# Strassen's seven block products in one stage of a two-layer hypergraph convolution

### What does this kernel compute?

```
h = relu(layer_norm(x))                                  # [8, 1024, 256]
def hypergraph_conv(x, adj, W, b):
    H = (adj != 0).astype(x.dtype)
    w = adj.reshape(N, -1)[:, :C]                        # adj's first row
    Dn = 1 / einsum('nce,ne->nc', H, w)                  # 0 where the sum is 0
    Be = 1 / H.sum(axis=1)
    m = Be[:, :, None] * einsum('nce,nch->neh', H, x @ W^T)
    return Dn[:, :, None] * einsum('nce,neh->nch', H, m) + b
h1 = relu(hypergraph_conv(h, adj, W1, b1))
h1 = layer_norm(h1) * gamma + beta
out = x + h + hypergraph_conv(h1, adj, W2, b2)
```

### What was edited?

Six of the eight batches (those with offset 2 to 7) take stage B by Strassen's scheme: H and the edge means are each cut into 2 x 2 blocks, seven block products replace eight, and their operands and results are sums of blocks. The sums of incidence blocks are formed on VectorE in 16-bit words that hold two 8-bit values each, with 2^-6 in place of 1 in those batches. The edge means of these batches are kept in 32 bits (`tf`); ScalarE and VectorE split seven operands, and VectorE adds up the products. Stage F of the first six batches multiplies the HI and LO parts in two matmuls of 256 columns each instead of one of 512. The mean and the squares of z's layer norm are summed by ScalarE's activations for these batches, no longer by VectorE. Degrees and incidence tiles of VectorE and the turned loads of SyncE's queue are placed in other stages. The middle entry of W1's operands becomes the difference of its two halves, which GpSimd and ScalarE form once.

```diff
+SMALL_ONE = 2.0 ** -6
+NEGATIVE = 17
...
+        tf = edge[:, :, :, :].rearrange("p t k d -> p t (k d)").bitcast(F32)
+        ts_ring = pt[:, :, :, :].rearrange("p d k c -> p (d k) c").bitcast(F32)\
+            .rearrange("p s (t c) -> p s t c", c=P)
+        junk = xf[:, :, :].rearrange("p s o -> p (s o)").bitcast(BF16)
+        save_21 = pt[:, 0, :, C // 2:C].bitcast(F32)
+        save_12 = pt[:, 1, :, 0:C // 2].bitcast(F32)
+        middle = pt[:, 0, :, 0:C // 2].bitcast(F32)
...
+            def seven_products(b):
+                def product(k, moving, at):
+                    pe.wait_ge(tk_ready, b.late(OPERANDS, k + 1))
+                    for m in range(T // 2):
+                        for part in (HI, LO):
+                            last = nc.tensor.matmul(bank("B", b, at), tk[:, k, part, m, :],
+                                                    moving[:, :, m // 2, :, m % 2],
+                                                    start=(m == 0 and part == HI),
+                                                    stop=(m == T // 2 - 1 and part == LO))
+                    last.then_inc(m_done, 1)
+                for q in range(QUARTERS):
+                    pe.wait_ge(inc_t_ready[q], b.count(16, 16))
+                pe.wait_ge(xf_ready, b.next(-1).count(T, 4))
+                product(LEFT_21, quarter(b, 1, 1), AT_Y12)
+                pe.wait_ge(hs_step, b.late(H_STEPS, 1))
+                product(LEFT_DIAG, h_sum(DIAG), AT_Y21)
+                product(RIGHT_12, quarter(b, 0, 0), AT_V1)
+                pe.wait_ge(hs_step, b.late(H_STEPS, 4))
+                product(LEFT_12, h_sum(DOWN), AT_V2)
+                pe.wait_ge(hs_step, b.late(H_STEPS, 5))
+                pe.wait_ge(mid_step, b.late(MIDDLE, 1))
+                product(LEFT_1, h_sum(ROW_2), AT_Y21)
+                product(RIGHT_2, h_sum(ROW_1), AT_Y12)
+                pe.wait_ge(hs_step, b.late(H_STEPS, 6))
+                pe.wait_ge(mid_step, b.late(MIDDLE, 2))
+                product(RIGHT_21, h_sum(UP), AT_V1)
...
-                        if b.offset < PAIRED:
-                            last = nc.tensor.matmul(acc[:, :], nodes(b, ct, et), edge[:, et, :, :],
-                                                    start=(et == 0), stop=(et == T - 1))
-                            continue
...
-                    stage_b(Batch(0, n + 1))
+                    seven_products(Batch(0, n + 1))
...
+            def operand_hi(b, k):
+                if k in (LEFT_1, RIGHT_2):
+                    act.wait_ge(tf_ready, b.late(T, T if k == RIGHT_2 else T // 2))
+                    source = edge_block(*((0, 0) if k == LEFT_1 else (1, 1)))
+                else:
+                    act.wait_ge(ts_ready, b.late(5, (LEFT_12, LEFT_21, LEFT_DIAG, RIGHT_12, RIGHT_21).index(k) + 1))
+                    source = t_sum(k)
+                if k == LEFT_1:
+                    wait_reuse(act, m_done, b.late(OPERANDS, 0))
+                copy(tk[:, k, HI, :, :], source).then_inc(tk_hi, 1)
+            def seven_hi(b, j):
+                dt, half, scale = ((1, 1, 1), (0, 1, -1), (1, 0, 1), (0, 0, 1))[j]
+                act.wait_ge(mid_step, b.late(MIDDLE, j + 3))
+                copy(pt[:, dt, HI, BANK * half:BANK * (half + 1)], bank("B", b, j),
+                     scale=scale * PT_SCALE / SMALL_ONE).then_inc(pt_hi, 1)
...
+                act.wait_ge(m_done, b.late(OPERANDS, 1))
+                act.wait_ge(tk_ready, b.late(OPERANDS, OPERANDS))
+                copy(save_21, halves(bank("B", b, AT_Y12))).then_inc(saved, 1)
+                act.wait_ge(m_done, b.late(OPERANDS, 3))
+                copy(save_12, halves(bank("B", b, AT_V1))).then_inc(saved, 1)
...
+            def z_relu_sum(b, t):
+                act.wait_ge(c_drained, b.count(T, t + 1))
+                nc.scalar.activation(z[:, t, :], z[:, t, :], ACT.Relu,
+                                     accum_out=z_sum[:, t:t + 1]).then_inc(z_relu, 1)
+            def z_mean_half(b, half):
+                ts = slice(T // 2 * half, T // 2 * (half + 1))
+                act.wait_ge(z_relu, b.count(T, ts.stop))
+                copy(z_mean[:, ts], z_sum[:, ts], scale=-1.0 / DH).then_inc(mean_done, 1)
+            def z_square_tile(b, t):
+                if t % (T // 2) == 0:
+                    act.wait_ge(mean_done, b.count(2, t // (T // 2) - 1))
+                act.wait_ge(z_stat, b.count(T, t))
+                nc.scalar.activation(z_junk[:, :], z[:, t, :], ACT.Square, bias=z_mean[:, t:t + 1],
+                                     accum_out=z_square[:, t:t + 1]).then_inc(z_stat, 1)
...
+                    for t in range(T // 2):
+                        z_relu_sum(b, t)
+                    z_mean_half(b, 0)
+                    for t in range(T // 2, T):
+                        z_relu_sum(b, t)
+                        z_square_tile(b, t - T // 2)
+                    z_mean_half(b, 1)
+                    for t in range(T // 2, T):
+                        z_square_tile(b, t)
+                    act.wait_ge(z_stat, b.count(T, T))
+                    nc.scalar.activation(z_ln[:, 1, :], z_square[:, :], ACT.Sqrt, bias=eps[:, :],
+                                         scale=1.0 / DH).then_inc(z_step, 2)
...
-                    t1_hi_part(b, et)
+                    act.wait_ge(be_step, b.count(4, 2 * (et // (T // 2)) + 2))
+                    copy(tf[:, et, :], bank("A", b, et)[:, 0:DIN],
+                         scale=be[:, b.slot, et:et + 1]).then_inc(tf_ready, 1)
+                    if et == T // 2 - 1:
+                        operand_hi(b, LEFT_1)
+                        operand_hi(b, LEFT_12)
...
+            def operand_sum(b, k):
+                if k == LEFT_12:
+                    dve.wait_ge(tf_ready, b.late(T, T // 2))
+                    dve.wait_ge(c_done, b.count(T, 0))
+                    a, c, op = (0, 0), (0, 1), ALU.add
+                elif k == LEFT_21:
+                    dve.wait_ge(tf_ready, b.late(T, T))
+                    a, c, op = (1, 0), (0, 0), ALU.subtract
+                elif k == LEFT_DIAG:
+                    a, c, op = (0, 0), (1, 1), ALU.add
+                elif k == RIGHT_12:
+                    a, c, op = (0, 1), (1, 1), ALU.subtract
+                else:
+                    dve.wait_ge(tk_ready, b.late(OPERANDS, LEFT_12 + 1))
+                    a, c, op = (1, 0), (1, 1), ALU.add
+                V.tensor_tensor(t_sum(k), edge_block(*a), edge_block(*c), op).then_inc(ts_ready, 1)
+            def operand_lo(b, k):
+                dve.wait_ge(tk_hi, b.late(OPERANDS, k + 1))
+                source = edge_block(0, 0) if k == LEFT_1 else edge_block(1, 1) if k == RIGHT_2 else t_sum(k)
+                V.tensor_tensor(tk[:, k, LO, :, :], source, tk[:, k, HI, :, :], ALU.subtract).then_inc(tk_ready, 1)
+            def diagonal_sum(b):
+                for q in range(QUARTERS):
+                    dve.wait_ge(inc_t_ready[q], b.count(16, 16))
+                wait_reuse(dve, m_done, b.late(OPERANDS, 0))
+                V.tensor_tensor(words(h_sum(DIAG)), words(quarter(b, 0, 0)), words(quarter(b, 1, 1)),
+                                ALU.add).then_inc(hs_step, 1)
+            def negated(b, i, half):
+                V.tensor_scalar(words(h_sum(i)), words(quarter(b, half, half)), NEGATIVE, None,
+                                ALU.mult).then_inc(hs_step, 1)
+            def difference(b, i, half):
+                dve.wait_ge(hs_step, b.late(H_STEPS, 3))
+                V.tensor_tensor(words(h_sum(i)), words(h_sum(i)), words(quarter(b, 1 - half, half)),
+                                ALU.bitwise_xor).then_inc(hs_step, 1)
+            def row_sums(b):
+                both = hs[:, ROW_1:ROW_2 + 1, :, :, :, :].rearrange("p i t k c s -> p (i t) k c s")
+                V.tensor_tensor(words(both), words(inc_t[:, b.slot, :, 0:2, :, :]),
+                                words(inc_t[:, b.slot, :, 2:4, :, :]), ALU.add).then_inc(hs_step, 1)
+            def middle_sum(b, step):
+                first = halves(bank("B", b, AT_Y21))
+                if step == 1:
+                    dve.wait_ge(saved, b.late(2, 1))
+                    dve.wait_ge(m_done, b.late(OPERANDS, 2))
+                    V.scalar_tensor_tensor(out=middle, in0=first, scalar=1.0, in1=save_21,
+                                           op0=ALU.mult, op1=ALU.add).then_inc(mid_step, 1)
+                else:
+                    dve.wait_ge(saved, b.late(2, 2))
+                    dve.wait_ge(mid_step, b.late(MIDDLE, 1))
+                    V.tensor_tensor(middle, middle, save_12, ALU.add).then_inc(mid_step, 1)
+            def last_sum(b, j):
+                at = halves(bank("B", b, j))
+                dve.wait_ge(m_done, b.late(OPERANDS, j + 4))
+                if j == 0:
+                    dve.wait_ge(mid_step, b.late(MIDDLE, 2))
+                V.scalar_tensor_tensor(out=at, in0=at, scalar=1.0, in1=(middle, save_21, save_12, middle)[j],
```

(162 more changed lines are left out.)

150 lines of the change are left out of this document (95 added, 55 removed).

### Where does the old version spend its time?

One profiled execution on the slowest core, in us unless ns is written; L12 is line 12 of the kernel. 1 busy time (PEld: TensorE's weight loads), 2 busy tenths in 40 slices (PEclk: granted clock), 3 DMA queues, 4 the chain that ended last, 5 costly groups with the idle time before them and its releaser, 6 DMA issues.

```text
span 631.9 us, 11398 instructions
## 1 busy us (share of the span) xinstructions
PE 625.3 (99%) x4482; PEld 431.9 (68%) x4482; DVE 491.9 (78%) x1189; ACT 293.2 (46%) x541; POOL 112.2 (18%) x142
## 2 busy tenths in 40 slices
PE   8999999999999999999999999999999999999998
PEld 4657577478574876648675586756858468586887
DVE  6799968996689786897869967889678996289632
ACT  4567654553636336363353644436453463225620
POOL 0105329130400304004040041201231021000000
PEclk9999999999999999999999999999999999999999
DMA  8971791069300892109911199002970047000701
GB/s 336 306 216 34 175 325 35 1 156 282 163 34 1 193 301 108 34 0 230 330 42 34 33 219 349 1 33 72 214 315 15 21 103 165 1 1 2 200 2 66
DMA packets 113444, 81.35 MB, mean 129 GB/s; under 512 B 102128, under 2 KB 102768, under 8 KB 108400
## 3 DMA queue, kind: packets, MB, share of 16 engines
q1 hardware_dynamic: 113392, 80.64, 44.5%
HBM read 47.07 MB, written 8.39 MB: 88 GB/s over the span
## 4 chain that ended last, share of the span: by engine, by line
PE 90%; DVE 7%; DMA 1%; ACT 1%; issue 0%; SPq 0%; DVEq 0%
PE acc L629 15%; PE acc L567 15%; PE acc L610 13%; PE acc L664 13%; PE acc L588 11%; PE acc L545 7%; PE acc L547 7%; PE acc L668 4%; PE acc L646 2%; DMA adj_in<-adj 1%; PE acc L482 1%; PE acc L484 1%; DVE incidence L967 1%; DVE edge_means L1135 1%; DVE z L1042 1%; DVE stat L1047 1%
## 5 line engine op out<-in xcount | busy, mean ns | idle before, releaser
L705 ACT ACTIVATE edge_means<-acc,edge_inverse 128x256 f16<-128x256 f32 x128 | 55.2, 473 | 116.7 <-PE acc L629 70.2
L567 PE MATMUL acc<-incidence_t,edge_means 128*128 128x512 fp8e4 x448 | 98.0, 379 | 1.1 <-DVE edge_means L1135 1.1
L629 PE MATMUL acc<-xw_split,incidence 128*128 128x256 f16 x896 | 99.0, 273 | 0.0
L545 PE MATMUL acc<-h_split,incidence 128*128 128x257 f16 x448 | 98.6, 273 | 0.0
L547 PE MATMUL acc<-h_split,incidence 128*128 128x256 f16 x448 | 98.6, 273 | 0.0
L629 PEld LDWEIGHTS acc<-xw_split,incidence 128*128 128x128 fp8e4 x896 | 87.6, 98 | 11.6 <-DVE xw_split L1078 0.2
L610 PE MATMUL acc<-w_split,z 128*128 128x256 f16 x768 | 85.3, 273 | 0.0
L425 POOL TENSOR_TENSOR residual<-x_in,b_row 128x256 f32<-128x256 f32 x48 | 39.8, 851 | 251.8 <-DMA out<-residual 251.8
L588 PE MATMUL acc<-w_split,pt_split 128*128 128x512 f16 x384 | 84.2, 379 | 0.0
L664 PE MATMUL acc<-edge_means,incidence_t 128*128 128x512 f16 x384 | 83.9, 379 | 0.0
L610 PEld LDWEIGHTS acc<-w_split,z 128*128 128x128 f16 x768 | 75.1, 98 | 9.1 <-issue 0.2
(11 more groups left out here) (101 smaller groups left out, 740.4 us busy)
## 6 DMA issues: line engine op xcount, KB each, us to landing
adj_in<-adj SPq DMA_DIRECT2D x32, 1024.0 KB, 10.3
out<-residual SPq DMA_DIRECT2D x32, 256.0 KB, 2.4
x_in<-x SPq DMA_DIRECT2D x7, 1024.0 KB, 5.4
edge_weights<-adj SPq DMA_DIRECT2D x7, 512.0 KB, 3.7
x_in<-x SPq DMA_DIRECT2D x2, 512.0 KB, 4.6
z<-w1t SPq DMA_DIRECT2D x1, 512.0 KB, 13.1
xw_split<-w2t SPq DMA_DIRECT2D x1, 512.0 KB, 14.1
incidence_t<-incidence SPq DMA_TRANSPOSE x32, 3.4
```

The costliest lines, as they stand in the source:

```text
L545: nc.tensor.matmul(acc[:, 0:ONE + 1], edges(b, ct, et), h0[:, ct, 0:ONE + 1], start=(ct == 0), stop=False)
L567: last = nc.tensor.matmul(acc[:, :], edge[:, et, part, P * dt:P * (dt + 1)], nodes(b, slice(4 * half, 4 * (half + 1)), et), start=(et == 0 ...
L629: last = nc.tensor.matmul(acc[:, 0:DOUT], edges(b, ct, et), xw[:, ct, part, :], start=(ct == 0 and part == HI), stop=(ct == T - 1 and part ...
L705: return nc.scalar.activation(o, i, ACT.Copy, **kw)
```

### How fast was the old version?

| what | value |
|---|---|
| time, median of 3 runs | 633.87 us |
| the profiled execution's own time / its span | 633.94 us / 631.9 us |
| TensorE (PE) busy | 625.3 us, 99% |
| VectorE (DVE) busy | 491.9 us, 78% |
| ScalarE (ACT) busy | 293.2 us, 46% |
| GpSimd (POOL) busy | 112.2 us, 18% |
| chain that ended last | PE 90%, DVE 7%, DMA 1%, ACT 1% |
| granted TensorE clock | 9 (90% or more) in all 40 slices |

### What was predicted before the run?

The prediction took TensorE to bound the kernel: 633.87 us less 9.9 us (10.5 us saved in stage B, 0.6 us back in stage F) gives 624.0 us; with about 2 us of stalls, 626.0 us, range 622.5 to 636.0 us.

### What happened to the run time?

The edit cost 1.8% of the run time.

The kernel after takes 645.79 us (median of 4 runs, 644.48 to 646.98) where the one before takes 633.89 us (median of 4 runs): a ratio of 1.0185, 95% interval 1.0172 to 1.0198. It became slower by about 12 us; the forecast was 626.0 us.

What follows compares the result with a forecast made beforehand.

Steps and rivals of the forecast that it cites:

- TensorE alone gives 624.0 us: Whole kernel: stage B saves 10.5 us over six batches, unpaired stage F returns 0.6 us, so 633.87 - 9.9 = 624.0 us.
- VectorE's busy time rises to 68.8 to 74.6 us in a round: VectorE, steady round: loses 13.1 us, gains 13.6 us of passes and 4.8 or 10.6 us of 16-bit incidence sums.
- the lower bound of 4.8 us: VectorE's 7,168 16-bit words of incidence sums in a round: 4.8 us at the incidence comparison's rate, 687 ns per 1,024.
- I expect small stalls before the fifth product and around stage D, about 2 us in all.: TensorE stalls before stage B's fifth product and around stage D, from VectorE's in-order work: about 2 us in all.
- The strongest way to the other side, a round of 78.5 us and 641 us in all: VectorE: slow 16-bit sums plus 4 us of ScalarE waits make rounds 1.2 us longer, 641 us; slower overall had 0.18.

### Why was the prediction wrong?

The main cause of the slowdown: the seven products save TensorE 1.73 us a round, but their sums and splits on VectorE, with the squares of z's layer norm on ScalarE, make a loop in which VectorE and ScalarE wait for each other and which needs 78.4 us a round where TensorE needs 74.9 us. VectorE works 66.3 us of it and waits 10.8 us for ScalarE; in a full round it no longer waits for TensorE at all (4.5 us before). TensorE stands still instead, ahead of stage D and at the start of B behind it. Two runs on either side show it. With the saved product multiplied anyway the kernel took 645.56 us, as long as without it (645.79 us). With 64 instead of 512 columns squared on ScalarE and VectorE's list of instructions untouched, the round was 74.90 us with TensorE busy throughout, and the kernel took 627.69 us.

Point by point:

- *TensorE alone gives 624.0 us.* Held for the rounds. Stage B went from 13.82 to 12.09 us (1.75 us forecast, 1.73 measured), unpaired stage F from 13.82 to 13.97 us (0.10 forecast, 0.15 measured). With fewer columns squared, six rounds took 435.4 us against 444.9 us before, the 9.6 us that this makes (9.9 us forecast). That kernel's 627.69 us lie above 624.0 us by the opening and the end.
- *VectorE's busy time rises to 68.8 to 74.6 us in a round.* Too high. It is 66.34 us, from 62.46 us. The round before was read 0.84 us too long, because the six stretches added up to 77.30 us where the round is 76.46 us. The 16-bit sums cost 4.3 us a round ((8.1 + 7.3 + 6.1 + 4.5) / 6), under the lower bound of 4.8 us.
- *"I expect small stalls before the fifth product and around stage D, about 2 us in all."* This step failed. It weighed VectorE's busy time against the length of the round and named its waits, but gave all stalls 2 us; the rounds lost 18.3 us. VectorE's waits for ScalarE are 10.8 us in a round: 3.1 us for the first high part of B's result, 2.6 us for the squares, up to 0.7 us before six of z's eight low parts, 1.3 us for the edge means, and smaller ones. Each is short and none looks like a bottleneck, but they lie on one loop from one round to the next, and 66.3 + 10.8 us is more than TensorE's 74.9 us. The place was partly right: five stages D started late, by 10.6 us together; before the fifth of the seven products, which waits for a bank that VectorE drains, TensorE paused for 0.1 us in three of six rounds.
- *What a stop costs beyond itself* was left out of the sum. Five stages D together with the start of B behind them took 6.7 us more than before; in the two longest the granted clock was at 0.86 on average. A lower clock wasn't needed for the loss: with the saved product multiplied anyway the clock was 1.00 throughout and the time the same.
- *The strongest way to the other side, a round of 78.5 us and 641 us in all*, named the right mechanism, VectorE's work with its waits for ScalarE. That its round met the measured 78.40 us was luck: it had VectorE's work at 74.6 us, by slow 16-bit sums that didn't come (66.34 us measured), and the waits at 4 us (10.8 us measured). Its 641 us counted from the round read too long; from 76.46 us such a round makes about 646 us.
- The opening and the end were not in the sum either. Up to the second stage D 2.75 us are lost. TensorE waits 2.5 us there (1.1 us before) for edge means that VectorE forms 0.9 us later than before, and the matmuls behind this stop, partly at half the clock, take 13.79 instead of 12.10 us. At the end the last stage D waits 1.0 us for a DMA. No run took these parts alone.

What tells the loop from its parts: moving the first half of the edge inverses ahead of the sums, so that stage D could start at once, left the time at 645.55 us and moved the stop into the middle of D. Leaving the incidence sums out for five of six batches, 4.5 us of VectorE a round, gave 634.76 us. Putting z's statistics back on VectorE gave 662.01 us: so beside the seven products the move to ScalarE paid. No run took the seven products back alone, or the new places of degrees, incidence tiles and turned loads; how the lengthening of the loop is shared among them stays open.

### What carries over to other kernels?

Before taking work from the engine that bounds, follow the in-order lists of the others once around a steady round, and add their waits for each other to their busy time; waits for the bounding engine are slack and stay out. The sum, not the busy share, has to stay under the bounding engine's new round. Here VectorE's sum was 62.5 + 6.6 = 69.1 us under TensorE's 76.5 us before, and 66.3 + 10.8 = 77.1 us over its 74.9 us after; with fewer columns squared it was 65.5 + 8.1 = 73.6 us, and TensorE never stopped in the round. The sum is a lower bound, as pauses that the profile's list of waits leaves out are not in it. A kernel in which the second engine stops waiting for the first (here 23.9 us of waits for stage A's counts, all but those of the opening, fell to nothing) has changed its bound, whatever the busy shares say. Two cheap tests settled it here: put the saved work back, and see whether the time moves; and shorten one wait of the loop on an engine that is half idle.

### What did the runs show of the hardware?

A stop of TensorE of 2.33 us ahead of stage D was followed by a stretch at 1.2 GHz, half of full speed. Three stretches of that stage D (the clock is the figure behind GpSimd's, 0.50 for 1.2 GHz):

```profile
305.00:307.00 2.00, 2.00 (x12) 1.40 (x10) 2.00 (x4) 0.69 (x2) 0.00 (x0) 0.50 0.97 393
307.00:309.00 2.00, 2.00 (x18) 1.72 (x17) 1.56 (x6) 0.69 (x2) 0.00 (x0) 0.89 1.05 442
309.00:311.00 2.00, 2.00 (x21) 1.80 (x19) 1.08 (x2) 1.55 (x5) 0.00 (x0) 1.00 0.96 406
```

It cost 12.16 - 10.48 = 1.68 us, over two thirds of the stop again. Behind the stops of 1.60, 1.66 and 1.90 us stage D was read at 1.00. The length of the stop alone does not decide: in the opening of the kernel after, the second batch's stage B stopped for 2.47 us, and with fewer columns squared for 2.51 us. The rest of that stage B, in this order:

```profile
71.25:85.04 13.79, 13.79 (x57) 5.88 (x58) 11.68 (x36) 11.00 (x20) 3.23 (x4) 0.88 0.89 225
71.91:84.01 12.10, 12.10 (x57) 5.45 (x58) 10.28 (x34) 10.72 (x20) 3.06 (x4) 1.00 0.87 205
```

The clock fell behind the shorter stop and not behind the longer.

VectorE's operations on two 16-bit streams ran at about twice the rate of mixed ones: 672 ns for 1,024 words, where a subtraction of 1,024 elements with a 32-bit operand, the only one of that length in the same profile, took 1,225 ns. The Trainium skill, "VectorE: DVE Perf Modes", section "What auto-detection actually checks", states that the engine takes the double-rate mode 2×_1P if every tensor is 16-bit with a step of one, and that `tensor_tensor` reaches this mode at most; the trace agrees. The first of the incidence sums, of the same length, took 1,021 ns in the mean; in all six batches an addition of GpSimd ran beside it.

Of z's 64 low parts, the 38 with no addition of GpSimd beside them took 0.68 to 0.69 us, and so did nine at which the addition began later; the 17 that began while one was running took 0.81 to 1.29 us, mostly 1.10 to 1.21 us (809 ns in the mean of all, 756 ns before). The Trainium skill, "SBUF — State Buffer", section "Summary: rules for kernel authors", states that when a VectorE operation has two inputs in SBUF (the on-chip memory) and a GpSimd operation reads SBUF, the second to issue blocks until the first finishes; the trace agrees, at 0.4 to 0.5 us for most.

A sum that an activation forms on the side cost an instruction of its own on ScalarE here: 186 to 187 ns, 16 times a round, 3 us.
